# A Strassen transformer layer on eight cores: fillers one step later, 18 down sums, and halved first tiles

**Profiler page.** One profiled execution on the slowest core, in us unless ns is written; L12 is line 12 of the kernel. 1 busy time (PEld: TensorE's weight loads), 2 busy tenths in 40 slices (PEclk: granted clock), 3 DMA queues, 4 the chain that ended last, 5 costly groups with the idle time before them and its releaser, 6 DMA issues.

```text
span 2480.5 us, 35641 instructions; the slowest of 8 cores (2446.6 to 2480.5 us)
## 1 busy us (share of the span) xinstructions
PE 2385.7 (96%) x11904; PEld 1119.2 (45%) x11904; DVE 1294.1 (52%) x2362; ACT 739.3 (30%) x1535; POOL 167.7 (7%) x244
## 2 busy tenths in 40 slices
PE   4999999896999999999999999999999999999998
PEld 2544455453444444444444444444444444444443
DVE  5430477675833576666766612046656566671212
ACT  2331477674622333323232200003232323310000
POOL 0000000000000000000000001011000000000101
PEclk8888999998999999999999999999999999999999
DMA  9430355677355488888885467886555444446875
GB/s 223 117 72 6 64 115 120 128 154 164 103 176 172 153 186 170 164 165 166 171 163 106 110 170 183 231 215 104 91 90 90 86 85 86 86 124 169 197 231 102
DMA packets 148808, 341.57 MB, mean 138 GB/s; under 512 B 17940, under 2 KB 57492, under 8 KB 142228
## 3 DMA queue, kind: packets, MB, share of 16 engines
q0 software_dynamic: 46192, 155.67, 37.3%
q1 hardware_dynamic: 100328, 179.42, 23.0%
q10 hardware_dynamic: 2112, 4.19, 0.5%
HBM read 396.32 MB, written 78.12 MB: 191 GB/s over the span
## 4 chain that ended last, share of the span: by engine, by line
PE 89%; ACT 3%; DVE 3%; DMA 3%; issue 2%; DVEq 0%; SPq 0%; POOL 0%; ACTq 0%; POOLq 0%
PE pb L628 43%; PE pb L702 21%; PE pb L526 9%; PE pb L510 6%; PE pb L469 3%; PE pb L482 3%; DMA x1t<-xo 1%; DVE stats L808 1%; ACT ex L1176 1%; ACT qao L1152 1%; ACT pt L1166 1%; PE pb L548 1%; PE pb L714 1%; PE pb L454 1%; DMA wvt_sb<-wvt 0%
## 5 line engine op out<-in xcount | busy, mean ns | idle before, releaser
L628 PE MATMUL pb<-xh,wraw 128*128 128x512 f16 x2816 | 636.7, 379 | 0.0
L628 PE MATMUL pb<-xh,wsum 128*128 128x512 f16 x2112 | 484.9, 379 | 2.2 <-DVE x1t L847 1.2
L628 PEld LDWEIGHTS pb<-xh,wraw 128*128 128x128 f16 x2816 | 275.5, 98 | 332.0
L628 PEld LDWEIGHTS pb<-xh,wsum 128*128 128x128 f16 x2112 | 206.5, 98 | 251.9 <-issue 3.2
L702 PE MATMUL pb<-dring,h 128*128 128x512 f16 x1408 | 305.8, 379 | 4.0 <-DVE h L975 4.0
L510 PE MATMUL pb<-xg,wqb 128*128 128x512 f16 x1024 | 242.1, 384 | 20.6 <-ACT qao L1152 13.4
L526 PE MATMUL pb<-wot,qao 128*128 128x512 f16 x1024 | 229.2, 381 | 25.4 <-DVE x1t L847 25.4
L702 PEld LDWEIGHTS pb<-dring,h 128*128 128x128 f16 x1408 | 137.6, 98 | 170.5 <-issue 4.9
L702 PE MATMUL pb<-dring,hs 128*128 128x512 f16 x968 | 210.7, 379 | 0.0
L949 DVE TENSOR_TENSOR ev<-ev,ev 128x512 f32<-128x512 f32 x88 | 60.9, 692 | 208.5 <-ACT ev L1269 208.5
L1257 ACT COPY ev<-pb 128x512 f32<-128x512 f32 x88 | 51.6, 586 | 392.6 <-PE pb L628 354.6
(11 more groups left out here) (129 smaller groups left out, 2448.5 us busy)
## 6 DMA issues: line engine op xcount, KB each, us to landing
dring<-dnsums SPq DMA_DIRECT2D x297, 256.0 KB, 3.9
wraw<-gt POOLq DMA_DIRECT2D x44, 1024.0 KB, 8.7
wraw<-ut POOLq DMA_DIRECT2D x44, 1024.0 KB, 8.3
draw<-dnt POOLq DMA_DIRECT2D x44, 512.0 KB, 9.0
dnsums<-dsum SPq DMA_DIRECT2D x44, 512.0 KB, 7.1
dnsums<-draw SPq DMA_DIRECT2D x44, 384.0 KB, 6.1
xb<-xo SPq DMA_DIRECT2D x16, 1024.0 KB, 5.9
x1t<-xo SPq DMA_DIRECT2D x16, 1024.0 KB, 6.7
```

Source lines behind the costliest of these rows:

```text
L628: i = pe.matmul(ph(bank), lhsT=w[:, c, :], rhs=x[:, :, c, :], start=(first and c == 0), stop=(c == 7), skip_group_check=True)
```

**Old kernel.**

| | before |
|---|---|
| time, median of 3 runs | 2465.76 us (2465.34 to 2467.31) |
| the profiled execution's own time | 2482.06 us |
| its span, slowest core (core 5) | 2480.5 us |
| spans of the other cores | 2446.6 to 2477.7 us |
| PE busy | 2385.7 us (96%) |
| DVE busy | 1294.1 us (52%) |
| ACT busy | 739.3 us (30%) |
| chain that ended last | PE 89%, ACT 3%, DVE 3%, DMA 3%, issue 2% |
| mean granted clock, by core | 0.978 (cores 1, 5) to 0.993 (cores 2, 3) |

**Computes.**

```python
def _layernorm(x, axis=-1, eps=1e-5):
    m = jnp.mean(x, axis=axis, keepdims=True)
    v = jnp.var(x, axis=axis, keepdims=True)
    return (x - m) / jnp.sqrt(v + eps)
# attention: h = layernorm(x)
q, k, v = h @ wq.T, h @ wk.T, h @ wv.T        # split into 16, 4, 4 heads
mask = (k_pos <= q_pos) & ((k_pos < 4) | (k_pos >= q_pos - 256 + 1))
attn = masked_softmax(q @ k.T / sqrt(128), mask)
x = x + (attn @ v) @ wo.T
# feed-forward: h = layernorm(x)
g = (h @ gate_w.T) * gate_s
u = (h @ up_w.T) * up_s
x = x + ((silu(g) * u) @ down_w.T) * down_s
```

**Change tried.** In the attention the query fillers are one step shifted: 11 whole ones instead of 12 at the start, and the halves of the others begin in odd steps, as do those of the output projections (first step 103, not 104). ScalarE copies a query projection out ahead of the attention output; VectorE does the statistics of an output projection a step later and behind the step's normalisation. 18 units of down sums, not 20, lie in the attention. In GpSimd's queue the query weight of head 13 comes ahead of the down loads 12 and 13, only two down loads (16 and 17) stand between output weights, and the last quarter of these waits until the first token tile x1t has landed. In stage one a token tile comes in as two halves; VectorE normalises the first half and ScalarE the second; two tiles, not one, are asked for ahead of the value weights, and the key weight is asked for later (after the second half of the sixth tile).

```diff
     def q_at(n):
-        if n < 12:
+        if n < 11:
             return 8 + n, (0, 1)
-        if n < 100:
-            return 20 + (n - 12) // 2, (n % 2,)
+        if n < 101:
+            return 19 + (n - 11) // 2, ((n - 11) % 2,)
         return None
     def q_done(n):
-        if 1 <= n <= 12:
+        if 1 <= n <= 11:
             return 7 + n
-        if 12 < n <= 100 and n % 2 == 0:
-            return 20 + (n - 14) // 2
+        if 13 <= n <= 101 and n % 2 == 1:
+            return 19 + (n - 13) // 2
         return None
     def q_ready(eng, n):
...
         else:
             eng.wait_ge(a_q, n // 2 + 1 if n < 8 else n - 3)
-    O_FIRST, O_IN = 104, 14
+    O_FIRST, O_IN = 103, 14
     def o_at(n):
         if O_FIRST <= n < O_FIRST + 2 * O_IN:
-            return (n - O_FIRST) // 2, n % 2
+            return (n - O_FIRST) // 2, (n - O_FIRST) % 2
         return None
     def o_done(n):
-        if O_FIRST + 2 <= n <= O_FIRST + 2 * O_IN and n % 2 == 0:
+        if O_FIRST + 2 <= n <= O_FIRST + 2 * O_IN and (n - O_FIRST) % 2 == 0:
             return (n - O_FIRST - 2) // 2
         return None
...
-    D_ATT = 20
+    D_ATT = 18
     def d_step(u):
         return 8 + 5 * u
...
         return None
     def d_quartet(u):
-        return 1 + 3 * (u - D_ATT) // 2
+        return 1 + 4 * (u - D_ATT) // 3
     def d_raw(u):
         i = 3 + u % 2 if u >= D_ATT else 0 if u % 2 == 0 else 1 if u < 7 else 2
...
             rw = a_rows(b)
             if i == 0:
                 pe.wait_ge(m_idh, 16)
-            pe.wait_ge(v_norm, i + 1)
             for hf in range(2):
+                pe.wait_ge(a_norm if hf else v_norm, i + 1)
                 if i >= 1:
                     pe.wait_ge(a_tr, 2 * (i - 1) + hf + 1)
                 for c in range(8):
...
             rw = a_rows(b)
             x, bs, ag = xbuf[i % 4], bst[i % 2], bag[i % 2]
             mean, var, sd, rs, nb = (ag[0:rw, k:k + 1] for k in range(5))
-            dve.wait_ge(m_x[i % 4], 16 * (i // 4 + 1))
             for k in range(4):
+                if k % 2 == 0:
+                    dve.wait_ge((m_x, m_y)[k // 2][i % 4], 16 * (i // 4 + 1))
                 dve.bn_stats(bs[0:rw, k, :], x[0:rw, 512 * k:512 * k + 512]).then_inc(v_st, 1)
             dve.wait_ge(v_st, 4 * (i + 1))
             dve.bn_aggr(ag[0:rw, 0:2], bs[0:rw]).then_inc(v_sg, 1)
...
             dve.wait_ge(v_nb1, i + 1)
             if i >= 2:
                 dve.wait_ge(t_tr, 2 * (i - 1))
-            dve.tensor_scalar(xnst[i % 2][0:rw, :], x[0:rw, :], rs, nb,
+            dve.tensor_scalar(xnst[i % 2][0:rw, 0:1024], x[0:rw, 0:1024], rs, nb,
                               ALU.mult, ALU.add).then_inc(v_norm, 1)
         for i in range(NBT):
...
         for n in range(NSTEP + 1):
             if o_done(n) is not None:
                 o_add(o_done(n))
-                o_stats(o_done(n))
-                if o_done(n) % 4 == 3:
-                    o_mean(o_done(n) // 4)
             if n < NPR:
                 overlay(n)
             if 1 <= n <= NPR:
                 reciprocals(n - 1)
             if n < NPR:
                 maxima(n)
+            if o_done(n - 2) is not None and o_done(n - 2) % 4 == 3:
+                o_scale(o_done(n - 2) // 4)
             if 1 <= n <= NPR:
                 normalise(n - 1)
+            if o_done(n - 1) is not None:
+                o_stats(o_done(n - 1))
+                if o_done(n - 1) % 4 == 3:
+                    o_mean(o_done(n - 1) // 4)
             if n >= 3 and n % 2 == 1 and (n - 3) // 2 < NIT:
                 triangles((n - 3) // 2)
             if d_unit(n):
                 for k in d_unit(n)[1]:
                     d_sum(d_unit(n)[0], k)
-            if o_done(n - 1) is not None and o_done(n - 1) % 4 == 3:
-                o_scale(o_done(n - 1) // 4)
         def x_sums(sp):
             if sp == 0:
...
             act.activation(bag[i % 2][0:rw, 2:3], bag[i % 2][0:rw, 1:2], AF.Sqrt,
                            bias=cst_sb[0:rw, 1:2]).then_inc(a_sd, 1)
+        def ln1_apply(i):
+            rw = a_rows(TILES[i])
+            act.wait_ge(v_nb1, i + 1)
+            if i >= 2:
+                act.wait_ge(t_tr, 2 * (i - 1))
+            act.activation(xnst[i % 2][0:rw, 1024:2048], xbuf[i % 4][0:rw, 1024:2048], AF.Identity,
+                           bias=bag[i % 2][0:rw, 4:5], scale=bag[i % 2][0:rw, 3:4]).then_inc(a_norm, 1)
+
         def ln1_evacuate(i):
             b = TILES[i]
             rw = a_rows(b)
...
                         "p (t k) -> p t k", t=4)).then_inc(a_k, 1)
         act.wait_ge(m_const, 16)
+        act.activation(stats[:, 20:21], cst_sb[:, 1:2], AF.Sqrt)
         ln1_sqrt(0)
+        ln1_apply(0)
         for i in range(5):
             ln1_evacuate(i)
             ln1_sqrt(i + 1)
+            ln1_apply(i + 1)
             v_copy(i)
         ln1_evacuate(5)
         ln1_sqrt(6)
+        ln1_apply(6)
         for i in range(6, NBT + 1):
             if i < NBT:
                 ln1_evacuate(i)
             if i + 1 < NBT:
                 ln1_sqrt(i + 1)
+                ln1_apply(i + 1)
             v_copy(i - 1)
             if i == 7:
                 k_copies(0)
...
             if n == 5:
                 sink_values()
         for n in range(NSTEP + 1):
+            if q_done(n) is not None:
+                q_evacuate(q_done(n))
             if n >= 5 and n % 2 == 1 and (n - 5) // 2 < NIT:
                 ao_copy((n - 5) // 2)
-            if q_done(n) is not None:
-                q_evacuate(q_done(n))
             if 0 <= n - 2 < NPR:
                 pt_copy(n - 2)
             if n >= 4 and n % 2 == 0 and (n - 4) // 2 < NIT:
                 sink_copy((n - 4) // 2)
             if n < NPR:
                 exponentials(n)
-            if o_done(n - 1) is not None and o_done(n - 1) % 4 == 3:
-                ln2_apply(o_done(n - 1) // 4)
+            if o_done(n - 2) is not None and o_done(n - 2) % 4 == 3:
+                ln2_apply(o_done(n - 2) // 4)
         act.wait_ge(m_gu, 32)
         def xt_copies(t):
...
         for i in range(NBT):
             if i >= 4:
                 sp_.wait_ge(v_norm, i - 3)
-            if 1 <= i <= 2:
-
-                sp_.wait_ge(m_wv[i - 1], 16)
+                sp_.wait_ge(a_norm, i - 3)
+            if 2 <= i <= 3:
+
+                sp_.wait_ge(m_wv[i - 2], 16)
             b = TILES[i]
-            sp_.dma_start(out=xbuf[i % 4][0:a_rows(b), :], in_=a_src(b)).then_inc(m_x[i % 4], 16)
+            sp_.dma_start(out=xbuf[i % 4][0:a_rows(b), 0:1024], in_=a_src(b)[:, 0:1024]
+                          ).then_inc(m_x[i % 4], 16)
+            sp_.dma_start(out=xbuf[i % 4][0:a_rows(b), 1024:2048], in_=a_src(b)[:, 1024:2048]
+                          ).then_inc(m_y[i % 4], 16)
             if i == 0:
                 sp_.dma_start(out=cst_sb, in_=dcst).then_inc(m_const, 16)
             if i == 3:
...
             sp_.dma_start(out=ddt[nn, 3:7, :, c, :].rearrange("f p n -> p f n"),
                           in_=d_out(u)).then_inc(m_dsum[u % 2], 16)
-        for u in range(19):
+        for u in range(D_ATT):
             d_store(u)
...
         sp_.wait_ge(t_q, 64)
         x1_in(0)
         x1_in(1)
-        d_store(19)
         for t in range(NT):
             if t >= 9:
                 xt_store(t - 1)
...
             pool.dma_start(out=wvt_sb[:, 8 * i:8 * i + 8, :], in_=dwvt[:, 8 * i:8 * i + 8, :],
                            max_dma_last_dim=8192).then_inc(m_wv[i], 16)
-        for i in (2, 3):
-            pool.wait_ge(m_x[i], 16)
+        pool.wait_ge(m_y[1], 32)
         pool.dma_start(out=wkt_sb, in_=dwkt.rearrange("h p c i -> p h c i"),
                        max_dma_last_dim=8192).then_inc(m_wk, 16)
         pool.dma_start(out=idb, in_=dide).then_inc(m_mask, 16)
...
         d_load(11)
         wq_load(12)
         wq_load(14)
+        wq_load(13)
         d_load(12)
         wq_load(15)
         d_load(13)
-        wq_load(13)
         d_load(14)
         d_load(15)
...
             for i in range(2):
                 if i == 0:
                     pool.wait_ge(t_q, 48 + 4 * g + 4)
+                if (g, i) == (3, 0):
+
+                    pool.wait_ge(m_x2[0], 16)
                 pool.dma_start(out=wot_sb[g][:, 8 * i:8 * i + 8, :], in_=dwot[g, :, 8 * i:8 * i + 8, :],
                                max_dma_last_dim=8192).then_inc(m_wo[2 * g + i], 16)
-                if (g, i) in ((0, 0), (0, 1), (1, 1), (2, 0)):
-                    d_load(16 + 2 * g + i if g < 1 else 17 + g)
+                if (g, i) in ((0, 1), (1, 0)):
+                    d_load(16 + g)
         def o_rsqrt(t):
             mean, var, ve, rs, nb = (bag[t % 2][:, i:i + 1] for i in range(5))
```

More of the change, by code:

```diff
@@ L234, in build_nc @@
     m_x = [sem(f"m_x{i}") for i in range(4)]
+    m_y = [sem(f"m_y{i}") for i in range(4)]
     m_wq = [sem(f"m_wq{i}") for i in range(4)]
@@ L251, in build_nc @@
```

(2 more changed lines are left out.)

**Predicted.** The prediction took TensorE to bound the kernel, so only its idle time and slow stretches could be won: 20 and 2, 5, 8, 0 and 4 us, together 39, about 37 expected, giving 2429 us, between 2414 and 2446.

**Effect.** Run time went down by 1.4%.

The changed kernel took 2438.65 us (median of 4 executions, 2420.34 to 2440.58) against 2466.24 us (4 executions, 2465.34 to 2467.31): a ratio of 0.986, 95% interval 0.9821 to 0.99, or 27.6 us less. Executions in which a whole die fell to a much lower clock are left out of every comparison here.

A forecast was written before the change was run, and what follows sets the result against it.

The forecast's parts named there:

- The first token tile: Output fillers in the attention: TensorE's 20.2 us wait for this tile goes, 20 us and 2 us of clock.
- The shift of the fillers: Attention: beginning fillers in odd steps puts the values ahead of them and hides the copies, 8 us and 5 us.
- the query copies: Query fillers in the attention: 13.4 us in 44 waits, hidden except for the whole fillers at the start, 8 us.
- the additions: Output fillers in the attention: twelve short waits for the addition, 5.2 us, hidden by the values ahead, 5 us.
- Head 13's query weight: Attention: TensorE's 7.1 us wait for a query weight moves rather than goes, counted 0.
- The slower end: Attention: down loads behind weights late for five units, each holding VectorE then TensorE 8.7 us, 2473 us; slower 0.02.
- The start: First tiles: of 21.4 us of TensorE waits for normalised tiles, two tiles ahead of value weights save 4 us.

**Why the prediction was mostly right, and where it was off.**

The forecast was 2429 us, from a sum of 39 us, and a range of 2414 to 2446; the time was 2438.65 us. The main cause of the gain is in the attention, which with its output projections became 40 us shorter (621.5 to 581.2 us). Two parts of the change make it: the first token tile of the output additions no longer comes late, and the fillers no longer wait for the copy of the one before. Taken back singly they cost 22.4 and 22.7 us, together 5 us more than the 40, so they are not quite separate. That only 27.6 us show in the time is, as far as the runs tell, a matter of the granted clock (6). That the sum came near the stages' 41 us is in part luck: it had the fillers 10 us too small, the feed-forward part's loss at nothing, and did not see those 5 us.

1. **The first token tile (counted 22 us with the clock).** The prediction took TensorE's wait of 20.2 us for this tile, and 2 us of slow matmuls after it, to go, as the last output weights come behind the tile. With the 20 units of down sums and their loads put back, the attention with output projections took 22.4 us longer; on core 2 the tile was 28.9 us under way and TensorE waited 20.3 us for its first addition. So the size was right, and the order of tile and weights was the right place to look; the means was wrong. The change holds the last weights until the tile has landed, and that hold did nothing that shows: with it alone taken out the kernel took 2419.1 us, against 2420.3 us of the changed one's execution without cores at a low clock, and the tile landed in 5.7 us on core 2 (7.6 us with the hold). What counts is what is queued when the tile is asked for. Before, a down load and three megabytes of weights had been asked for 3 to 5 us ahead of it, and it took 25.3 us. With the 20 units put back, it took 26.4 to 30.4 us on the seven cores where weights were asked for 0.4 to 1.7 us ahead of it, and 9.5 us on the one where it was asked for 0.6 us ahead of them, though a store of down sums stood right ahead of it on all eight. The Trainium skill, "DMA: Bandwidth & Descriptors", section "Issuing engines are not separate DMA queues", says that transfers started by different engines "run on the same 16 DMA engines and interleave with each other"; the trace agrees, as the tile on SyncE's queue took 25.3 us behind weights on GpSimd's and 5.7 us where it was asked for ahead of them.

2. **The shift of the fillers (counted 8 us for the query copies and 5 us for the additions).** This term was mis-sized: 13 us were counted, and with the steps of before and their order of work put back the attention with output projections took 22.7 us longer. The direction was right: with the values ahead of the filler ScalarE has the time to copy the last projection out, and the 13.4 us of waits for it fall to 1.6 us on core 2. But a pair of steps went from 5.88 to 5.49 us, 0.39 us, while the waits name only 0.23 us of each, as the matmul ahead of a wait loses its overlap with the next; the sum took the waits, and cut even them.

3. **Head 13's query weight (counted 0).** The prediction said that TensorE's wait for this weight, 7.1 us on the slowest core, would move rather than go. It did: down load 12 came behind a weight that cannot be loaded until its slot is free, VectorE stood 5.8 us for it on core 2, and TensorE 3.7 to 6.9 us by core. With that load alone put ahead again the kernel took 2414.8 us, against 2419.1 us of the kernel without the hold on the same chip; the attention with output projections was 4.3 us shorter than in the changed kernel, and no such wait was over 2.6 us on any core. The slower end that the prediction feared, five late units in order, did not come: VectorE stood 4.8 to 7.9 us for down loads in the attention, by core, and not 44.

4. **The start (counted 4 us).** The prediction hoped to save part of the first wait for normalised tiles by asking for two tiles ahead of the value weights. The size was close, 5 to 6 us at full clock; the place was mostly wrong. The first 60 us are as idle as before (30.2 us on core 2 before, 30.0 after): with two tiles ahead, the value weights come later, and a wait for them of 8.8 us, not 2.6, replaces what the tiles gave. By the first matmul of the keys, at some 70 us, the cores at full clock are 1.3 us ahead (medians 72.1 and 70.8 us). Most of the gain lies behind that, between 60 and 222 us, where the waits for tiles fell from 9.9 to 1.2 us on core 2; with the whole first stage of before put back they were 10.0 us again. That ScalarE's half of the normalising did it is likely but not shown, as it wasn't taken back alone.

5. **The feed-forward part (not in the sum).** It became 4 us longer in the middle of the cores (1601.6 to 1605.8 us; 1603.6 to 1605.6 us in the other traces of kernels with 18 units in the attention). With two more units in it and each set closer to the next, GpSimd's queue waits longer for down stores and holds the gate and up weights up. That this wait costs the 4 us is not shown: with the 20 units put back it fell to 22.8 us on core 2 for the down loads, but the part still took 1603.3 us. Waits of all engines on core 2, 794 to 1100 us, of the changed kernel:

```profile
POOL draw L1473 <- DMA dnsums<-dsum: 137.2, 14, 18.5
...
DVE wsum L929 <- DMA wraw<-gt: 41.8, 10, 9.0
```

Of the kernel before, in a stretch of the same length from 836 us on:

```profile
POOL draw L1454 <- DMA dnsums<-dsum: 30.9, 12, 3.8
```

6. **The granted clock (not in the sum).** The stages give about 41 us, and so do executions of the same kind: 41.4 us on a second chip, where both kernels had cores at a mean clock of 0.975 to 0.985, and 46 us between 2466.24 us and the one of the four executions of the changed kernel without any such core, 2420.34 us. In the other three a pair of neighbouring cores had a mean clock of 0.982 to 0.984; in the one with a trace the pair stood at 0.81 between 100 and 200 us and began its scores some 22 us later. The 2465 to 2467 us of the kernel before in that comparison fit its executions without such cores (2465 to 2474) and not those with (2480 to 2490), so it was probably without them; its cores weren't listed there, and this is inferred. So the 27.6 us probably compare unlike executions, and the forecast was short of the change's own gain, 41 to 46 us, rather than beyond it.

**What to carry to other kernels.**

When a transfer on the path is late, look at what is queued in the microseconds ahead of its request, on any queue, and move the request; a hold on later transfers was worth nothing here once the request was first. A copy that must be done before one PSUM bank is used again wants other TensorE work between, and such a short wait cost more here (0.39 us a pair) than the waits' column said (0.23). A load that waits for a slot holds all behind it in its queue, so the loads whose conditions are long met go ahead of it.

**What the runs showed of the hardware that was not expected.**

Between 100 and 200 us, while TensorE was busy for 93 to 100% of the time, some cores were granted 0.81 of the clock and others 1.00 in the same execution. In the three traces that have them they are pairs of neighbours (0 and 1, 4 and 5 before; 6 and 7 after; 2 and 3, 4 and 5, 6 and 7 in the changed kernel on the second chip), and from 700 us on all cores were granted 1.00. Such a pair began its scores some 22 us later, in the kernel before (241 to 243 against 219 to 222 us) as in the changed one (237 and 239 against 213 to 217 us). On one chip the kernel before had them in none of six executions and took 2465 to 2474 us, on another in all seven, and took 2480 to 2490 us. A comparison within 1% needs the cores' clocks of both sides.

A transfer of one megabyte asked for half a microsecond behind others took almost three times as long as one asked for half a microsecond ahead of them: in the kernel with the 20 units put back the first token tile took 26.8 us where the first of three megabytes of weights was asked for 0.4 us ahead of it, and 9.5 us where it was asked for 0.6 us ahead of them.
